# CLS row as a tile of the retrieval's pipeline, column centring moved behind the phasors, routing sums in two banks

## The edit

- Phasors: the centring of the output weight (and its extra column) leaves this stage and is the first thing that VectorE does in the retrieval; its products go to another scratch tile. The three operations for the gate factors are placed behind the squares, ahead of the wait for the root.
- Retrieval: the CLS tile is tile -1 of the one pipeline, instead of a pipeline of its own that is run first. TensorE waits for the centring at the CLS tile's first and last use of it.
- Feed-forward: three of the eleven routing sums (jobs 1, 6 and 10) go into the second bank of the second product, and the wait of the transposes counts only the jobs that stay in their bank; the last job (10, the spots) is issued behind the transposes of unit 3 and no longer ahead of the last chunk of unit 2. VectorE, not GpSimd, normalises unit 3, and GpSimd makes the marks at that point. The two halves (k = 0, 1) of the transposed columns are signalled, split and waited for one by one. The base additions of the second image are made eight in a row after a unit's chunks, instead of one behind each chunk.

```diff
                 V.memset(mag[:, CLS:NT], 0.0)
-                V.tensor_scalar(gg[:, 0, :], t3[:, :, COL_G], 0.1, 0.1, ALU.mult, ALU.add)
-                done(V.tensor_scalar(gg[:, 1, :], t3[:, :, COL_G], -0.5, 0.5, ALU.mult, ALU.add))
-                V.tensor_scalar(gg[:, 1, :], gg[:, 1, :], sc["posw"], None, ALU.mult)
                 for out, x in zip(others(cosine), others(angle)):
                     magnitude(out, x).then_inc(abs_done, 1)
-
-                dve.wait_ge(columns_summed, 1)
-                for k in range(KC):
-                    n = V.scalar_tensor_tensor(out=g["wout"][:, k, 0:DIM], in0=ps_wout[:, 0:DIM], scalar=-1.0 / DIM, in1=g["wout"][:, k, 0:DIM], op0=ALU.mult, op1=ALU.add)
-                done(n)
-                for k in range(KC):
-                    V.scalar_tensor_tensor(out=prods[:, k, 0:DIM], in0=g["wout"][:, k, 0:DIM], scalar=1.0, in1=g["wr_c"][:, :], op0=ALU.mult, op1=ALU.mult,
-                                           accum_out=g["wout"][:, k, DIM:DIM + 1])
 
                 dve.wait_ge(trig_ready, 2)
                 dve.wait_ge(sums_ready, 1)
...
                 V.tensor_tensor(pr[0][:, :, :, :], pr[0][:, :, :, :], pr[2][:, :, :, :], ALU.add).then_inc(square_ready, 1)
+
+                V.tensor_scalar(gg[:, 0, :], t3[:, :, COL_G], 0.1, 0.1, ALU.mult, ALU.add)
+                done(V.tensor_scalar(gg[:, 1, :], t3[:, :, COL_G], -0.5, 0.5, ALU.mult, ALU.add))
+                V.tensor_scalar(gg[:, 1, :], gg[:, 1, :], sc["posw"], None, ALU.mult)
                 dve.wait_ge(root_ready, 1)
...
-                n.then_inc(columns_summed, 1)
+                n.then_inc(g["columns_summed"], 1)
                 pe.wait_ge(trig_ready, 1)
...
         def order(eng, step, extra=None):
-            for s in range(1 + LAGS):
-                step(0, CLS, s, 1, None, s % 4)
-            for s in range(2 * LAGS):
-                step(1, 0, s, NPAIR, 0, s % 4)
+            for s in range(-1, 2 * LAGS):
+                step(1, s, NPAIR, 0, s % 4)
             with eng.Fori(2 * LAGS // 4, TPB // 4) as r:
                 for i in range(4):
-                    step(1, 0, r * 4 + i, NPAIR, 0, i)
+                    step(1, r * 4 + i, NPAIR, 0, i)
             for s in range(TPB, NPAIR + LAGS):
-                step(1, 0, s, NPAIR, 1 if s < NPAIR else B, s % 4)
+                step(1, s, NPAIR, 1 if s < NPAIR else B, s % 4)
                 if extra:
                     extra(s)
 
 
...
-                            after(pool, o_ready, no)
-                            if b is not None:
-                                pool.wait_ge(cls_kept, 2)
-                        elif not (isinstance(s, int) and s < 3):
-                            pool.wait_ge(o_ready, no - 2)
+                        pos = post[:, bass.ds(TPB if is_cls(s) else s - b * TPB, 1), :, :].rearrange("p a c f -> p (a c f)")
+
+
+                        after(pool, o_ready, no - 2)
+                        if isinstance(s, int) and s == 3:
+                            pool.wait_ge(cls_kept, 2)
...
                         no, t = n0 + s - 2, s - 2
-                        v = V[:, bass.ds((t0 + t) * DIM, DIM)]
+                        v = V[:, bass.ds(tile_of(t) * DIM, DIM)]
                         pe.wait_ge(masked_ready, no + 1)
-                        after(pe, y_ready, two_before(no, t))
+                        after(pe, y_ready, no - 1)
+                        if is_cls(t):
+                            pe.wait_ge(columns_taken, 1)
                         nc.tensor.matmul(ps_o[m][:, 0:DIM], masked[:, m, :], v, start=True, stop=False)
-                        if b is not None:
+                        if not is_cls(t):
                             pe.wait_ge(state_copied, states(t, b))
-                        nc.tensor.matmul(ps_o[m][:, 0:DIM], kq_t[:, m, 1, :], st[:, m if b is not None else 1, :],
+                        nc.tensor.matmul(ps_o[m][:, 0:DIM], kq_t[:, m, 1, :], st[:, m, :],
                                          start=False, stop=True).then_inc(o_ready, 1)
-                        if b is not None:
+                        if not is_cls(t):
                             nc.tensor.matmul(ps_state[0:LT, 0:DIM], kq[:, (q - 2) % 4, 0, 0:LT], v, start=False, stop=False,
...
+                        if is_cls(s - 4):
+                            pe.wait_ge(columns_centred, 1)
...
-                    if b is None and s == 0:
+                    if is_cls(s):
                         dve.wait_ge(kq_ready, 1)
-                        nc.vector.tensor_copy(kcls[:, :], kq[0:1, 0, 0, :]).then_inc(cls_kept, 1)
+                        nc.vector.tensor_copy(kcls[:, :], kq[0:1, q, 0, :]).then_inc(cls_kept, 1)
                         nc.vector.tensor_copy(vcls[:, :], V[0:1, CLS * DIM:NT * DIM]).then_inc(cls_kept, 1)
                     if live(s, 3, n):
                         no = n0 + s - 3
...
+                def centre_columns():
+
+                    dve.wait_ge(g["columns_summed"], 1)
+                    for k in range(KC):
+                        n = nc.vector.scalar_tensor_tensor(out=wout[:, k, 0:DIM], in0=ps_o0[:, 0:DIM], scalar=-1.0 / DIM, in1=wout[:, k, 0:DIM],
+                                                           op0=ALU.mult, op1=ALU.add)
+                    n.then_inc(columns_taken, 1)
+                    dve.wait_ge(columns_taken, 1)
+                    for k in range(KC):
+                        n = nc.vector.scalar_tensor_tensor(out=g["wide"][:, k, :], in0=wout[:, k, 0:DIM], scalar=1.0, in1=g["wr_c"][:, :],
+                                                           op0=ALU.mult, op1=ALU.mult, accum_out=wout[:, k, DIM:DIM + 1])
+                    n.then_inc(columns_centred, 1)
 
                 def extra(s):
...
+                centre_columns()
                 order(dve, step, extra)
...
-        def jobs_until(u):
-
-            return sum(at[0] < u or at[0] == u and at[1] not in (HALF_WAY, LATE) for at in JOBS)
+        MARKED = 3
+
+        JOBS = {(0, 4): 0, (0, 7): 1, (0, HALF_WAY): 2, (0, LATE): 3, (1, 1): 4, (1, 4): 5, (1, 7): 6, (1, HALF_WAY): 7, (1, LATE): 8, (2, 1): 9, (2, FC): 10}
+        SECOND = (1, 6, 10)
+
+        def bank_of(k):
+
+            return ps_y[1] if k in SECOND else ps_t0
+
+        def sums_until(u, second):
+
+            done = [k + 1 for at, k in JOBS.items() if (k in SECOND) == second and (at[0] < u or at[0] == u and at[1] not in (HALF_WAY, LATE))]
+            return max(done, default=0)
 
         def order(eng, unit):
...
                     pool.wait_ge(rstd_ready, u + 1)
-                    pool.wait_ge(xt_ready, u)
+                    pool.wait_ge(xt_ready, u * KC)
...
-                    if u + 1 < UNITS:
-                        normalise(u + 1, 1 - u % 2)
-                    if u == 2:
+                    if u + 1 == MARKED:
                         for e in range(2):
                             route_marks(nc, pool, g, f, e)
+                    elif u + 1 < UNITS:
+                        normalise(u + 1, 1 - u % 2)
                     if u + 2 < UNITS:
...
-                def normalise_first():
-
-                    dve.wait_ge(rstd_ready, 1)
+                def normalise(u, m):
+
+                    dve.wait_ge(rstd_ready, u + 1)
+                    after(dve, xt_ready, u * KC)
                     for i in range(UNIT):
-                        n = nc.vector.tensor_scalar(xn[:, i, :], hc[:, 0, i, :], ln_agg[:, i, 0:1], ln_rstd[:, i:i + 1], ALU.subtract, ALU.mult)
+                        n = nc.vector.tensor_scalar(xn[:, i, :], hc[:, m, i, :], ln_agg[:, i, 0:1], ln_rstd[:, i:i + 1], ALU.subtract, ALU.mult)
                     n.then_inc(xn_ready, 1)
 
                 def base_factors(u):
...
                 def low_xt(u):
-                    dve.wait_ge(xt_high, u + 1)
                     for k, src in enumerate((ps_t0, ps_t1)):
-                        t = nc.vector.tensor_tensor(xn_t[:, LO, k, :], src[:, :], high(xn_t[:, HI, k, :]), ALU.subtract)
-                    t.then_inc(xt_split, 1)
+                        dve.wait_ge(xt_high, u * KC + k + 1)
+                        nc.vector.tensor_tensor(xn_t[:, LO, k, :], src[:, :], high(xn_t[:, HI, k, :]), ALU.subtract).then_inc(xt_split, 1)
 
...
-                        route((u, c + 1))
+                        if c + 1 < FC:
+                            route((u, c + 1))
                         low_hid(u, c)
                         if exists(u + 1):
                             if c == 0:
                                 scale(u + 1)
                                 base_factors(u + 1)
+                                if u + 1 == MARKED:
+                                    normalise(u + 1, 1 - m)
                     if exists(u + 1):
                         low_xt(u + 1)
+                        route((u, FC))
                         weigh(u + 1, 1 - m)
                     if exists(u + 2):
...
                 def high_xt(u):
```

(99 more changed lines are left out.)

18 lines of the change are left out of this document (8 added, 10 removed).

## What the kernel has to compute

```python
# attention layer (x: 2 x 4097 x 256, layer-normed)
resonance_mag = jnp.abs(key_memory * jnp.conj(joint_query)).mean(-1, keepdims=True)
norm_res = resonance_mag / jnp.sqrt(positions)[None, :, None]
surprise = 0.5 * (1.0 - jnp.tanh(scale * (norm_res - thr)))
write_gate = jax.nn.sigmoid(surprise_scale * (surprise - 0.5) + surprise_bias)
Vg = (V_real * write_gate).astype(jnp.complex64)
...                                     # cumulative sums over the tokens, retrieved by the query phasors
total = gate * total + (1.0 - gate) * (jax.nn.sigmoid(pos_weight) * ret_pos)
mu = total.mean(-1, keepdims=True)
var = ((total - mu) ** 2).mean(-1, keepdims=True)
h = (total - mu) / jnp.sqrt(var + LN_EPS) * out_ln_g + out_ln_b
return h @ out_w + out_b
# feed-forward layer
weights = (jnp.einsum('bsd,do->bso', x, wr) + br)[..., 0]
_, idx = jax.lax.top_k(weights, k)      # k = 2048, kk = k - 1
sel = jnp.take_along_axis(x, sel_idx[:, :, None], axis=1)
h = jax.nn.gelu(jnp.einsum('bkd,dh->bkh', sel, w1) + b1)
y = jnp.einsum('bkh,hd->bkd', h, w2) + b2
y = y * jnp.take_along_axis(weights, sel_idx, axis=1)[..., None]
return jnp.zeros_like(x).at[batch_idx, sel_idx].set(y) + x
```

## Baseline

| | us |
|---|---|
| measured, median of 3 runs | 1084.26 (1083.99 to 1086.33) |
| the profiled execution's own time | 1081.95 |
| its span | 1080.2 |
| TensorE busy, share of the span | 994.9, 92% |
| VectorE, ScalarE, GpSimd busy | 743.3, 624.2, 534.1 |
| phasors | 613.5 to 629.2 |
| retrieval, CLS tile alone, then the 64 tiles | 629.5 to 640, then to 844 |
| feed-forward | 846 to the end |

### Profiler output for the unedited kernel

The page is one execution under the profiler, slowest core; times in us unless marked ns, Lnnn a source line. Parts: engine busy times, 40 slices in busy tenths (PEclk is TensorE's granted clock), DMA queues, the critical chain, the costliest instruction groups (busy, mean ns, idle before and its releaser), DMA issues. The chain is left out here.

```text
span 1080.2 us, 29595 instructions
## 1 busy us (share of the span) xinstructions
PE 994.9 (92%) x10661; PEld 870.3 (81%) x10661; DVE 743.3 (69%) x2085; ACT 624.2 (58%) x1571; POOL 534.1 (49%) x870
## 2 busy tenths in 40 slices
PE   6899999999869999999999859999998599799996
PEld 5678888888659999999999738888887488688885
DVE  6999999999736866666666635666887787644442
ACT  5667777777644455555554535555655466566651
POOL 4678888888762222222222123433565345655531
PEclk9999999999989999999999859999999799899998
DMA  7111101110000000000000000113312222122100
GB/s 213 32 32 32 29 29 29 29 33 13 3 2 2 2 0 0 0 0 0 0 0 1 1 12 21 58 39 118 118 40 79 78 80 79 59 84 83 45 25 19
DMA packets 44227, 41.01 MB, mean 38 GB/s; under 512 B 4948, under 2 KB 41464, under 8 KB 44152
## 3 DMA queue, kind: packets, MB, share of 16 engines
q1 hardware_dynamic: 41080, 31.63, 9.1%
q0 software_dynamic: 3072, 8.39, 2.5%
HBM read 19.04 MB, written 20.98 MB: 37 GB/s over the span
## 5 line engine op out<-in xcount | busy, mean ns | idle before, releaser
L751 ACT ACTIVATE hid<-bank,enc_b 128x256 f32<-128x256 f32 (+1 forms) x231 | 109.3, 473 | 58.6 <-PE bank L90 58.6
L88 PE MATMUL bank<-xn_t,enc_w 128*128 128x256 f32 (+1 forms) x462 | 132.8, 287 | 1.5 <-DVE xn_t L634 1.5
L90 PE MATMUL bank<-xn_t,enc_w 128*128 128x256 f32 (+1 forms) x462 | 129.1, 279 | 0.0
L89 PE MATMUL bank<-xn_t,enc_w 128*128 128x256 f32 (+1 forms) x462 | 129.0, 279 | 0.0
L421 POOL TENSOR_TENSOR V<-V 128x512 f32<-128x512 f32 x64 | 82.8, 1293 | 56.1 <-DVE V L342 51.5
L712 POOL TENSOR_TENSOR e_agg<-e_agg,eps 128x2 f32<-128x2 f32 (+1 forms) x33 | 9.1, 275 | 198.2 <-DVE e_agg L619 198.2
L88 PEld LDWEIGHTS bank<-xn_t,enc_w 128*128 128x128 f32 x462 | 87.4, 189 | 7.4 <-issue 5.5
L464 ACT ACTIVATE V<-bank 64x128 f32<-64x128 f32 x256 | 69.5, 272 | 39.8 <-PE bank L301 34.0
L90 PEld LDWEIGHTS bank<-xn_t,enc_w 128*128 128x128 f32 x462 | 87.6, 190 | 0.0
L89 PEld LDWEIGHTS bank<-xn_t,enc_w 128*128 128x128 f32 x462 | 87.4, 189 | 0.0
L1078 POOL TENSOR_TENSOR kq<-trig,gg 128x40 f32<-128x40 f32 (+1 forms) x65 | 18.5, 284 | 120.6 <-PE bank L1138 105.5
(11 more groups left out here) (324 smaller groups left out, 3335.4 us busy)
## 6 DMA issues: line engine op xcount, KB each, us to landing
V<-in_x_t SPq DMA_DIRECT2D x64, 128.0 KB, 2.2
rows<-h SPq DMA_DIRECT2D x16, 512.0 KB, 2.8
out<-h SPq DMA_DIRECT2D x16, 512.0 KB
ffn_raw<-in_ffn_w SPq DMA_DIRECT2D x2, 1024.0 KB, 7.7
th<-in_enc_w SPq DMA_DIRECT2D x1, 896.0 KB, 6.3
V<-in_qkv_w SPq DMA_DIRECT2D x3, 256.0 KB, 3.9
r_h<-rows,idx POOLq DMA_INDIRECT x32, 2.9
out<-f_res,idx POOLq DMA_INDIRECT x32, 2.4
```

Source lines behind the costliest of these rows:

```text
L88: nc.tensor.matmul(out, lhs[HI], rhs[HI], start=start, stop=False)
L89: nc.tensor.matmul(out, lhs[HI], rhs[LO], start=False, stop=False)
L90: return nc.tensor.matmul(out, lhs[LO], rhs[HI], start=False, stop=stop)
L751: nc.scalar.activation(hid[:, c, 0:n], ring[c % RING][:, 0:n], ACT.Gelu, bias=b1[:, c:c + 1]).then_inc(gelu_done, 1)
```

## Measured

Run time went down by 1.5%.

The changed kernel takes 1068.12 us (median of 4 runs, 1067.84 to 1069.67) against 1084.58 us (1083.99 to 1086.33) for the kernel before in the same comparison: a ratio of 0.9849, 95% interval 0.9832 to 0.9866, 16.5 us less. The profiled execution's span is 1066.2 us, against 1080.2.

What follows compares the result with a forecast made beforehand. Where the change acts, the prediction took the kernel as bound by TensorE's waits, not its matmuls. Its terms, 1.1 + 5.5 + 7.5 + 2 + 1.5 = 17.6 us, gave 1066.5 us, between 1061 and 1074.

Steps and rivals of the forecast that it cites:

- The marks: Feed-forward, around unit 2's marks: with VectorE normalising and the spots behind the transposes, about 7.5 us go.
- The CLS tile in the pipeline: Retrieval head: first pair tile starts 8.6 us after the CLS tile; as tile -1 it costs about 3.2; 5.5 us saved.
- The phasors: Phasors: without the centring km can start at about 620.1, not 621.19; 1.1 us saved, and the moved centring costs nothing.
- The routing sums and the halves of the columns: Feed-forward: 2 us of the 3.4 us wait for two routing sums, plus 1.5 us from the column halves.
- The expected payback: Feed-forward: only 2 of 3.4 us counted, since VectorE is late and its low halves will then be waited for.
- The base additions: Feed-forward: eight additions, about 4.3 us on ScalarE per unit, could delay the next Gelu; four times, 17.2 us lost, 1089 us.

## Looking back

### Why the prediction was right

The forecast was 1066.5 us, between 1061 and 1074, from a sum of 17.6 us; the kernel takes 1068.1, 16.5 us less than before. The direction and the total were right. (1084.26 less 17.6 is 1066.7; the 0.2 us change nothing.) Three of the five terms were too high, by 3.2 us together, and a gain of 1.8 us was missed, so part of the agreement is luck: two errors that cancel.

**The main cause.** TensorE waits less at several places that have little to do with each other, and spends less time at its low clock. Behind the phasors' start the changed kernel's trace is 15.9 us shorter, 10.8 of it idle time of TensorE and 5.1 busy time of the same matmuls. 10.9 of the 15.9 us lie in the feed-forward; with only the feed-forward changed the kernel took 1071.6 us against 1084.0 in the same comparison. The largest single part is the stretch in which the second image's marks are made, 5.65 us (60.07 to 54.42 us from the transposes of unit 2 to those of unit 4). There GpSimd took 9.89 us to normalise the next unit, and only then made the marks that TensorE waited for. That needs two edits, and each alone gives about half: with GpSimd normalising again the stretch took 2.84 us more, with the sums of the spots ahead of the last chunk again 3.26 us more. The hand-over makes the marks early (they end at 914.05 and not at 930.63 us); the later place lets TensorE run a chunk and eight transposes before it has to wait.

**The marks: 7.5 us forecast, 5.65 measured.** The mechanism was right, and the term was mis-sized. The forecast had the wait nearly gone, but once the marks are early the sums wait for VectorE's three blocks of 1.6 us for the positions, now behind its own 2.16 us of normalising: 2.4 us of waiting remain. And the clock fell again: granted 0.83 of full speed from 921 to 931 us, and the first quarter of the second product took 4.4 us (922.57 to 926.99), where at full clock it takes 3.1. That fall did not come in every execution: with the feed-forward alone changed TensorE had the same wait of 2.4 us, was granted 1.00 throughout, and the stretch took 53.7 us.

**The CLS tile in the pipeline: 5.5 us forecast, 4.4 measured in this pair of traces.** The forecast subtracted one step at the steady rate (3.2 us) from the 8.6 us that the tile took alone. At the head of the pipeline the tile costs more: TensorE had waited 9.9 us and was granted 0.50 of its clock, 1.2 GHz, from 631.75 to 645.7 us. Of the 7.3 us won at the first pair tile the pipeline gives back 3. The step from the second to the third pair tile alone gives back 2.5: it took 3.7 us and not 1.2, as two products of the CLS tile (1.7 us from start to start) and a wait of 0.9 us for GpSimd's next tile now stand in it. The later steps were slow before as well and give back 0.5. More than half of the 4.4 us is clock and not waiting: TensorE was busy 202.1 us for the retrieval's matmuls before and 199.6 us in the changed kernel, and its idle time fell by 1.9. The low clock lasted 18.8 us from the CLS tile's transposes before and 14.0 in the changed kernel. The size also varies by executions, as the clock rises sooner or later. The two traces with the tile alone took 211.4 and 210.9 us for the retrieval, the six with the tile in the pipeline 204.2 to 207.7; the low clock lasted 18.8 and 15.8 us in the two, 5.9 to 14.2 in the six. In two of these six (with GpSimd normalising again, and with the spots ahead of the last chunk) the clock was 1.00 from 640 us on and the retrieval took 204.2 us, so one pair of traces does not show that 5.5 was too high.

**The phasors: 1.1 us forecast, 0.94 measured,** less 0.13 us that the centring costs in its new place. The argument (km could start as soon as TensorE's sums end) was right to 0.1 us: it waits 0.26 us for them and starts 1.16 us earlier in the stage. With the centring put back alone, this stretch was 17.22 us again, as before. What the forecast missed is that the centring is not free beside GpSimd: the last operation of GpSimd's first tile took 0.44 us beside it and 0.25 without it.

**The routing sums and the halves of the columns: 2 + 1.5 us forecast, 3.43 measured together,** but divided otherwise. With two of the sums back in the first bank units 0 and 1 took 2.8 us more; the halves and what else changed there are worth 0.6. The halves were not run alone. In unit 0 these edits save 1.5 us (21.58 us before, 20.07 with those two sums back): the wait for the first split columns fell from 2.5 to 0.6 us, and in that trace the clock rose 6.5 us after the unit's first transposes and not after 10.7. Unit 1 gives 0.9 of it back (27.11 to 27.98). In that trace the clock fell to 0.50 behind the 1.9 us wait of its transposes, from 868 to 871 us, and the transposes with the first quarter of the second product took 5.5 us where they took 3.9 before, at full clock. So part of the 2.8 us is the clock in one execution. The expected payback did appear: where the transposes no longer wait, TensorE waits 1.1 us for VectorE's low halves in the first quarter of unit 0's second product (866.24 to 870.91, 4.7 us for 3.1).

**The base additions: forecast as the danger, in fact a gain of 1.8 us.** This step failed. I looked at the block of eight additions as something that could hold up the next unit, and not at what they did behind each chunk. There ScalarE needed 1.58 us for a chunk and TensorE 1.40, so the last chunks' halves came late, and the first quarter of the second product took 3.98 us instead of 3.09 in units 3 and 4. (The 1089 us that the forecast gave for that danger hold some 5 us for a falling clock that it took from no row.) At the end of the unit ScalarE has room: the block of eight takes 4.05 us, in a second product of 12 us. With the additions spread again alone, the stretch from unit 2 to unit 6 took 2.3 us more.

### What to carry to other kernels

Cut both traces at the same instructions and compare the stretches: parts of 1 to 3 us were clear there, when the runs of one kernel lay up to 4.5 us apart. Also look at TensorE's granted clock in each stretch: a part of 2 us or more can be the clock of one execution and not the change. When a wait is ended by an engine with two tasks of different urgency, move the bulky one to an engine with room, and also ask what will end the wait then: here another input of the same sum did, and about half of the gain came only with the sum placed later in TensorE's list. An engine whose busy share looks moderate can still be late by 0.2 us per step; compare its time per step with that of the bottleneck before putting optional work between its urgent instructions.

### What the runs showed of the hardware

GpSimd and VectorE slowed each other here on operands in SBUF. The four normalisations of 128x256 took 9.89 us (before) and 10.90 us (with GpSimd normalising again) while VectorE built at_row (the tokens' rows in one-hot form, 1.6 us a block), up to 3.88 and 4.58 us for one. GpSimd's median for the same instruction was 1.27 us before and its fastest 1.22. It goes the other way too: a VectorE instruction on 128x4 elements took 0.85 us beside the marks of GpSimd and 0.16 us before, when no marks ran beside it:

```profile
912.16 0.85 DVE L1701 SCALAR_TENSOR_TENSOR f_base_shift<-f_agg,f_rstd 128x4 f32<-128x4 f32 x1
```

The Trainium skill, SBUF — State Buffer, section "SBUF: two separate sides", says that the two engines share a pair of ports which one instruction holds exclusively for its whole length, among others a VectorE instruction with two SBUF inputs against a GpSimd one that reads SBUF. These traces agree: at_row has such a form (two inputs in SBUF). The short instruction, which has two as well, took five times its length and ended at 913.01 us, 0.02 us behind the first of the two instructions that make the marks (912.99).

The clock of TensorE at the head of the retrieval did not rise at the same time in all executions of the same instructions. Changed kernel, and then the kernel with the spots ahead of the last chunk, whose retrieval is the same:

```profile
640.00:645.00 5.00, 5.00 (x15) 4.14 (x16) 0.62 (x4) 3.15 (x7) 1.17 (x6) 0.50 0.00 0
645.00:650.00 5.00, 5.00 (x28) 4.26 (x27) 2.79 (x12) 2.44 (x9) 2.34 (x12) 0.93 0.01 2
```

```profile
635.00:640.00 5.00, 3.83 (x17) 2.29 (x16) 1.10 (x4) 2.07 (x7) 2.24 (x12) 0.86 0.00 0
640.00:645.00 5.00, 4.85 (x29) 4.28 (x30) 2.65 (x11) 3.73 (x11) 1.91 (x11) 1.00 0.01 2
```

The columns are the stretch, its length, busy time and instructions of TensorE, its weight loads, VectorE, ScalarE and GpSimd, then granted clock, DMA share and GB/s. In the first TensorE is at 0.50 (1.2 GHz) until 645.7 us, 14.0 us after the CLS tile's transposes, though it was busy in all of the 5 us from 640. In the second it is at full clock (2.4 GHz) 6.0 us after them. The difference is 2.9 us by the fifth pair tile, which one profile of each kernel would have put down to the kernel.
